# Cross attention: where two maximum steps, the next keys and the join of the maxima stand in a unit

### What is the reference?

```python
def xattn(q, kv, Wq, Wk, Wv, Wo, bo):            # q: (2, 512, 256), kv: (2, 1024, 128)
    qh = (q @ Wq).reshape(B, N, 16, 64).transpose(0, 2, 1, 3)
    kh = (kv @ Wk).reshape(B, M, 16, 64).transpose(0, 2, 1, 3)
    vh = (kv @ Wv).reshape(B, M, 16, 64).transpose(0, 2, 1, 3)
    scores = jnp.einsum('bhnd,bhmd->bhnm', qh, kh) * 64 ** (-0.5)
    attn = jax.nn.softmax(scores, axis=-1)
    out = jnp.einsum('bhnm,bhmd->bhnd', attn, vh)
    return out.transpose(0, 2, 1, 3).reshape(B, N, 1024) @ Wo + bo

x = x + attn(layernorm(x), ...)                  # self attention, window of 128
x = x + xattn(layernorm(x), ctx_512, ...)
x = x + ffn(layernorm(x), ...)                   # 32 routed and 2 shared experts
```

### What does the change do?

The eight maximum steps of the next unit move up by one: two of them stand in the first section of a unit, none alone in the last. The key product of the unit after next moves ahead of the last section, the query product behind the last maximum step, and the waits on the shared bank MISC follow that order. DVE's and ACT's orders are changed to match, and DVE takes the inverses of the sums in other places. The turned maxima go to a score bank (M_BANK, bank 2) and not to X_BANK, so the first shift stands ahead of the second score. `nmx` is laid out anew, and the join is a reduction over its last axis in place of a minimum of two tensors. POOL splits the key weights first and the query weights later. In self attention the exponential over two banks is made as two, and the mask waits for the left one alone.

```diff
@@ -165,7 +165,7 @@
         before.close()
         pT = sx("pT", [P, KB, 2, T], F32)
         acc = sx("acc", [P, B, 2, T], F32)
-        nmx = sx("nmx", [P, 2, 2, QB], F32)
+        nmx = sx("nmx", [P, QB, 2, 2], F32)
         nm = sx("nm", [P, QB, 2, XD], F32)
         m_row = sx("m_row", [P, T], F32R)
         pick = sx("pick", [P, P], F32R)
@@ -221,7 +221,7 @@
         YF_BANK, G_BANK, C_BANK, U_BANK = 0, 4, 6, 7
 
 
-        S_BANK, X_BANK, O_BANK, MISC = 0, 4, 6, 7
+        S_BANK, M_BANK, X_BANK, O_BANK, MISC = 0, 2, 4, 6, 7
         Y_BANK = 0
 
         ctx_in = sem("ctx_in")
@@ -346,6 +346,7 @@
         odd_ok = sem("odd_ok")
         s_ps = sem("s_ps")
         exp_ok = sem("exp_ok")
+        left_ok = sem("left_ok")
         mask_ok = sem("mask_ok")
         pv_done = sem("pv_done")
         y_ok = sem("y_ok")
@@ -618,15 +619,15 @@
                 for b in range(B):
                     unit = p * B + b
                     tail = last and b == 1
+                    add_exps(unit, b, 1)
                     if b == 0 and not last:
-                        split_w(p + 1, base, WQ, wq_ok, [(wx_in, p * 16 + 32), (q_ps, unit + 2)])
-                    add_exps(unit, b, 1)
+                        split_w(p + 1, base, WK, wk_ok, [(wx_in, p * 16 + 32), (k_ps, k_count(unit + 1, 1))])
                     if not first and not tail:
                         normalise(unit - 2, b)
                     add_exps(unit, b, 2)
                     add_exps(unit, b, 3)
                     if b == 0 and not last:
-                        split_w(p + 1, base, WK, wk_ok, [(k_ps, k_count(unit + 1, 1))])
+                        split_w(p + 1, base, WQ, wq_ok, [(q_ps, unit + 2)])
                     if b == 1 and not last:
                         split_wo(p + 1, base)
                     add_exps(unit, b, 4)
@@ -773,10 +774,12 @@
 
                 act.wait_ge(s_ps, unit + 1)
                 act.wait_ge(pv_done, unit + 1)
-                k0 = 0 if n // NKV else 1
                 r = 4 + 2 * (n % 2)
-                act.activation(E[:, n % 2, k0:2], banks[:, r + k0:r + 2, :].rearrange("p a (h n) -> p a h n", n=P),
-                               ACT.Exp, scale=SCALE_A).then_inc(exp_ok, 1)
+                if n >= NKV:
+                    act.activation(E[:, n % 2, 0], banks[:, r].rearrange("p (h n) -> p h n", n=P), ACT.Exp, scale=SCALE_A)\
+                        .then_inc(left_ok, 1)
+                act.activation(E[:, n % 2, 1], banks[:, r + 1].rearrange("p (h n) -> p h n", n=P), ACT.Exp, scale=SCALE_A)\
+                    .then_inc(exp_ok, 1)
 
             def copy_out(unit, n):
 
@@ -841,7 +844,7 @@
 
             def copy_m(unit):
                 act.wait_ge(nm_ps, unit + 1)
-                act.activation(m_row[:], banks[:, X_BANK], ACT.Copy).then_inc(m_ok, 1)
+                act.activation(m_row[:], banks[:, M_BANK], ACT.Copy).then_inc(m_ok, 1)
 
             def exp_x(unit, kb):
 
@@ -894,11 +897,12 @@
                     if not more:
                         high_on(2, 4)
                         high_on(3, 6)
+                    if not last:
+                        high_k(unit + 2, b, 0)
                     for kb in (6, 7):
                         exp_x(unit, kb)
                     if not last:
                         high_q(unit + 2, b)
-                        high_k(unit + 2, b, 0)
                     if more:
                         copy_m(unit + 1)
 
@@ -1116,7 +1120,7 @@
                 def mask_unit(n):
 
                     if n >= NKV:
-                        dve.wait_ge(exp_ok, b * UNITS + n + 1)
+                        dve.wait_ge(left_ok, b * (UNITS - NKV) + n - NKV + 1)
                         dve.tensor_tensor(E[:, n % 2, 0], E[:, n % 2, 0], window[:].unsqueeze(1).broadcast_to([P, REP, P]),
                                           ALU.mult).then_inc(mask_ok, 1)
 
@@ -1223,7 +1227,7 @@
             def max_x(unit, s, bank=X_BANK):
                 dve.wait_ge(mx_ps, max_count(unit, s))
                 for h in range(2):
-                    dve.tensor_reduce(nmx[:, s // QB, h, s % QB:s % QB + 1], banks[:, bank + h], AX.X, ALU.max, negate=True)\
+                    dve.tensor_reduce(nmx[:, s % QB, h, s // QB:s // QB + 1], banks[:, bank + h], AX.X, ALU.max, negate=True)\
                         .then_inc(mx_ok, 1)
 
             def join_max(unit):
@@ -1232,7 +1236,7 @@
                 dve.wait_ge(mx_ok, max_count(unit, 7))
                 if not (isinstance(unit, int) and unit == 0):
                     dve.wait_ge(nm_ps, unit)
-                dve.tensor_tensor(nm[:, :, :, 0].rearrange("p q h -> p h q"), nmx[:, 0], nmx[:, 1], ALU.min).then_inc(nm_ok, 1)
+                dve.tensor_reduce(nm[:, :, :, 0], nmx[:], AX.X, ALU.min).then_inc(nm_ok, 1)
 
             def invert_sum(unit, b, i):
                 dve.wait_ge(sum_out, unit + 1)
@@ -1243,27 +1247,31 @@
                 for b in range(B):
                     unit, nb = p * 2 + b, 1 - b
                     more = not (last and b == 1)
-                    if not first:
-                        for i in (2, 3):
-                            invert_sum(unit - 2, b, i)
-                    if more:
-                        max_x(unit + 1, 0)
-                        low_k(unit + 1, nb, 1)
-                        for s in range(1, 5):
-                            max_x(unit + 1, s)
-                    if not (first and b == 0):
-                        for i in range(2 if more else 4):
-                            invert_sum(unit - 1, nb, i)
-                    if more:
-                        max_x(unit + 1, 5)
-                        max_x(unit + 1, 6)
+                    earlier = not (first and b == 0)
+
+                    def inverses(parts):
+                        if earlier:
+                            for i in parts:
+                                invert_sum(unit - 1, nb, i)
+
+                    if not more:
+                        inverses(range(4))
+                        break
+                    max_x(unit + 1, 0)
+                    max_x(unit + 1, 1)
+                    low_k(unit + 1, nb, 1)
+                    for s in range(2, 6):
+                        max_x(unit + 1, s)
+                    inverses((0, 1))
+                    max_x(unit + 1, 6)
+                    if not last:
+                        low_k(unit + 2, b, 0)
+                    max_x(unit + 1, 7)
+                    join_max(unit + 1)
+                    inverses((2,))
                     if not last:
                         low_q(unit + 2, b)
-                    if more:
-                        max_x(unit + 1, 7)
-                        join_max(unit + 1)
-                    if not last:
-                        low_k(unit + 2, b, 0)
+                    inverses((3,))
 
             spread([(stats_ok, NT)], var2_ok, sqrt2_ok, 0, measured=True)
             dve.wait_ge(hl_ok, 2 * NT)
@@ -1640,16 +1648,16 @@
 
             def next_max(unit, b, s):
 
-                if s == 0:
-                    pe.wait_ge(m_ok, unit)
                 pe.wait_ge(mx_ok, max_count(unit, s - 1))
                 max_step(unit, b, s)
 
             def turn_max(unit):
 
                 pe.wait_ge(nm_ok, unit + 1)
+                if not (isinstance(unit, int) and unit == 0):
+                    pe.wait_ge(ex_ok, kb_count(unit - 1, KB - 1))
                 for qb in range(QB):
-                    mm = pe.transpose(banks[:, X_BANK, qb * P:(qb + 1) * P],
+                    mm = pe.transpose(banks[:, M_BANK, qb * P:(qb + 1) * P],
                                       nm[:, qb].rearrange("p h d -> p (h d)"), ident[:])
                 mm.then_inc(nm_ps, 1)
 
@@ -1705,15 +1713,20 @@
                     before_ = (p, 0) if b else (p - 1, 1)
 
 
+                    if more and earlier:
+                        next_max(unit + 1, nb, 0)
                     score(unit, b, 0)
                     if not earlier:
-                        pe.wait_ge(mx_ok, max_count(0, 7))
+                        next_max(unit + 1, nb, 0)
+                    shift(unit, 0)
                     score(unit, b, 1)
-                    shift(unit, 0)
                     shift(unit, 1)
                     if more:
-                        next_max(unit + 1, nb, 0)
-                        pe.wait_ge(k_out, k_count(unit + 1, 0))
+                        next_max(unit + 1, nb, 1)
+                        if earlier:
+                            pe.wait_ge(q_out, unit + 2)
+                        else:
+                            pe.wait_ge(k_out, k_count(1, 0))
                         k_job(pair1, nb, 1)
                     if earlier:
                         weigh_x(unit - 1, *before_, 6)
@@ -1721,12 +1734,12 @@
 
 
                     if more:
-                        next_max(unit + 1, nb, 1)
+                        next_max(unit + 1, nb, 2)
                     for kb in (2, 3):
                         score(unit, b, kb)
```

(30 more changed lines are left out.)

### What does the profiler show before the change?

The page is one execution under the profiler, slowest core; times in us unless marked ns, Lnnn a source line. Parts: engine busy times, 40 slices in busy tenths (PEclk is TensorE's granted clock), DMA queues, the critical chain, the costliest instruction groups (busy, mean ns, idle before and its releaser), DMA issues.

```text
span 871.7 us, 14545 instructions
## 1 busy us (share of the span) xinstructions
PE 817.3 (94%) x4912; PEld 541.5 (62%) x4912; DVE 562.2 (64%) x908; ACT 377.6 (43%) x586; POOL 474.9 (54%) x377
## 2 busy tenths in 40 slices
PE   4989896799999999999999999999999999999997
PEld 3746564455455554545554544977888888888885
DVE  5448677666767767676777675876555555555554
ACT  4866564244444444545444445552223232323232
POOL 5233312288878787878787887303443434434430
PEclk9989898699999999999999989999999999999999
DMA  5730002000101010101000000202324333233231
GB/s 188 209 106 27 13 26 82 1 1 25 41 25 39 24 39 24 39 24 39 22 6 20 24 25 1 76 1 91 123 88 126 105 106 126 89 121 114 97 108 49
DMA packets 34722, 54.28 MB, mean 62 GB/s; under 512 B 3776, under 2 KB 22976, under 8 KB 34560
## 3 DMA queue, kind: packets, MB, share of 16 engines
q1 hardware_dynamic: 34688, 53.83, 19.2%
HBM read 44.25 MB, written 9.57 MB: 62 GB/s over the span
## 4 chain that ended last, share of the span: by engine, by line
PE 77%; DVE 15%; issue 3%; ACT 3%; DMA 1%; POOL 0%; DVEq 0%; ACTq 0%; SPq 0%; POOLq 0%
PE banks L1980 11%; PE banks L1904 10%; PE banks L1981 10%; PE banks L1982 10%; PE banks L1686 9%; PE banks L1667 9%; DVE nmx L1226 5%; PE banks L1638 4%; PE banks L1550 3%; PE banks L1675 3%; DVE rsum L1240 2%; PE banks L1695 2%; DVE nm L1235 2%; PE banks L1652 1%; PE banks L1523 1%
## 5 line engine op out<-in xcount | busy, mean ns | idle before, releaser
L594 POOL TENSOR_TENSOR acc<-acc,pT 128x1024 f32<-128x1024 f32 x94 | 223.6, 2379 | 16.5 <-POOL acc L594 10.6
L1226 DVE TENSOR_REDUCE nmx<-banks 128x1 f32<-128x512 f32 x256 | 163.0, 680 | 78.6 <-PE banks L1638 78.6
L853 ACT ACTIVATE pT<-banks 128x1024 f32<-128x1024 f32 x128 | 124.5, 1023 | 101.1 <-PE banks L1675 92.2
L649 POOL CAST wf_h<-wf_raw 128x512 fp32r<-128x512 f32 x64 | 47.2, 738 | 168.0 <-PE banks L1904 106.4
L1686 PE MATMUL banks<-pT,v_f 128*64 128x512 f32 x512 | 127.4, 609 | 0.0
L1982 PE MATMUL banks<-nT_h,wf_l 128*128 128x512 f32 x272 | 107.1, 394 | 0.0
L1981 PE MATMUL banks<-nT_l,wf_h 128*128 128x512 f32 x272 | 107.0, 393 | 0.0
L1980 PE MATMUL banks<-nT_h,wf_h 128*128 128x512 f32 x272 | 106.3, 391 | 0.0
L1393 DVE TENSOR_TENSOR hid_l<-hid,hid_h 128x512 fp32r<-128x512 f32 x68 | 65.8, 968 | 45.7 <-ACT hid_h L970 45.7
L970 ACT ACTIVATE hid_h<-hid 128x512 fp32r<-128x512 f32 x68 | 43.1, 633 | 107.2 <-DVE hid L1389 100.8
L1374 DVE TENSOR_TENSOR gc<-c_bc,sg 128x512 f32<-128x512 f32 x62 | 43.2, 698 | 60.2 <-ACT sg L966 60.2
(11 more groups left out here) (236 smaller groups left out, 1559.9 us busy)
## 6 DMA issues: line engine op xcount, KB each, us to landing
c_bc<-comb_dram SPq DMA_DIRECT2D x31, 512.0 KB, 4.0
wf_raw<-wf_dram SPq DMA_DIRECT2D x34, 384.0 KB, 4.3
v_dram<-v_st SPq DMA_DIRECT2D x32, 256.0 KB, 3.3
v_f<-v_dram SPq DMA_DIRECT2D x16, 512.0 KB, 3.3
wraw<-wx_dram SPq DMA_DIRECT2D x8, 320.0 KB, 3.7
x_sb<-x_dram SPq DMA_DIRECT2D x2, 512.0 KB, 4.0
ctxT<-ctxT_dram SPq DMA_DIRECT2D x1, 1024.0 KB, 7.5
out_dram<-y_out SPq DMA_DIRECT2D x4, 256.0 KB, 2.5
```

The source lines that it names most:

```text
L594: pool.tensor_tensor(dst, left, this, ALU.add).then_inc(add_ok, 1)
L853: act.activation(pT[:, kb].rearrange("p h t -> p (h t)"), banks[:, r:r + 2].rearrange("p h t -> p (h t)"), ACT.Exp).then_inc(ex_ok, 1)
L1226: dve.tensor_reduce(nmx[:, s // QB, h, s % QB:s % QB + 1], banks[:, bank + h], AX.X, ALU.max, negate=True)\
```

### How long did it take before?

| | |
|---|---|
| median of 3 runs | 872.83 us (871.97 to 876.46) |
| the profiled execution | 873.5 us, its span 871.7 us |
| PE busy in the span | 817.3 us (94%) |
| DVE, ACT, POOL busy | 562.2, 377.6, 474.9 us |
| 290 to 390 us (cross attention), busy of 100 us | PE 96.75, DVE 69.46, ACT 47.96, POOL 82.26; granted clock 1.00 |
| 60 to 160 us (mostly self attention), busy of 100 us | PE 84.35, DVE 75.09, ACT 56.31, POOL 29.29; granted clock 0.93 |
| 580 to 871 us (experts), busy of 291 us | PE 284.40; granted clock 1.00 |

### What happened to the run time?

New time over old: 0.9728, so faster.

The changed kernel takes 851.35 us (850.17 to 851.46) against 872.4 us before (872.83 with one run less); the ratio is 0.9728 with a 95% interval of 0.9692 to 0.9765. The profiled execution's span is 849.6 us (871.7 before). PE is busy 807.3 us in it (95%), DVE 550.8, ACT 381.5, POOL 477.7.

A forecast was written before the change was run, and what follows sets the result against it. PE was taken to set the pace in cross attention, busy about 97 of every 100 us, so only its idle time and work count. 872.8 - 11 (join) - 3 (lone maximum step) + 1 (new waits) = 860 us, range 854 to 869.

The forecast's parts named there:

- the hold of the join: End of a cross attention unit: VectorE's join, 2.04 us beside a GpSimd addition, would not be held with one operand; 11 us gained.
- the wait of 1.50 us at the end of the unit: Cross attention: PE stands 1.50 us before the turn of the maxima, the one large wait; 11.3 us lost in 8 units.
- the price of the change of shape: Cross attention: a maximum step no longer alone saves some 0.2 us in each of 14 units, 3 us in all.
- The allowance for new waits: 1 us added to the forecast time for new small waits.
- The way to a slower kernel: Cross attention: early query product waits 1.5 us for VectorE's low half of the keys in 14 units; 21 us lost, 881 us.
- The self attention's exponential: Self attention: the halved exponential was claimed to act off PE's path; no gain was counted for it.

### Why was the prediction wrong in size?

The direction and the main cause were right; the size was not: 12.8 us were forecast (872.8 to 860) and 21 measured (851.35 us), and the low end of the range was 854. The sum had three terms: 11 us for the join of the maxima that GpSimd held up, 3 us for a maximum step that no longer stands alone, and 1 us off for new waits. It put at nothing a second wait of PE in each unit and the end of cross attention. Of the 22.1 us between the two profiles, the hold of the join was worth 10.1 in the 13 steady units (those between the second and the 15th turn of the maxima), the second wait 4.3, the step's new place 0.5, the last but one unit with the stretch behind it 5.1, and what comes ahead of the steady units 1.4; 0.7 are not assigned.

**The main cause.** In cross attention the matrix engine PE sets the pace, and it stood where VectorE came late with the maxima of the next unit. Two things made VectorE late: the join of the maxima, an operation with two operands from SBUF that was held up to the end of a running GpSimd addition (2.03 to 2.26 us in place of 0.17, in the kernel before and in the changed one with the old join), and two inverses of 0.9 us each ahead of a reduction that PE needed soon. With the join alone made a reduction of one operand the kernel before took 859.58 us in place of 872.6, 13 us less; with two inverses cut to a column as well 854.02 us, another 5.6 less. With the old join put back alone the changed kernel took 859.60 us, 8.25 more. The changed kernel at 851.35 us has PE busy in 100.00 of 100 us.

**The step that held: the hold of the join.** The prediction read from one line of 2.04 us that ended with the GpSimd addition, from the least duration of the same line (173 ns), and from a reciprocal of one operand that takes 886 to 954 ns always, that a reduction of one operand would not be held, and set 11 us for it. All 16 joins of the changed kernel take 0.172 us, 15 of them with a GpSimd addition running beside them. In the steady units the hold was worth 6 x 1.68 = 10.1 us, and the unit of the 16th join, held too, became 1.75 us shorter with the join alone changed. That 11 came out so near was in part luck: it is the 11.3 us of listed waits, of which 1.7 stood at the first turn, behind a join of 0.17 us, and stayed. The Trainium skill, "SBUF — State Buffer", section "Who interferes with whom", says that a VectorE instruction with two SBUF inputs contends with a GpSimd instruction that reads SBUF, and that a reduction on this chip never does; the traces agree, with 2.23 us against 0.17 for the same join at the same place of the same order.

**The step that failed first: the short wait that was left out.** The prediction took up only the wait of 1.50 us at the end of the unit. At the seventh maximum step PE also stood, in every unit, 0.22 us by its start times, and the step behind the wait held it 0.43 us up to the next product in place of 0.33; in the list of waits this does not stand out, because the line of PE's matmul has no bracket and only its weight load has one (0.49 us, ended by VectorE). It was worth 0.33 us in each of 13 units, 4.3 us; cutting two inverses took a unit of the kernel with the join alone from 22.74 to 22.41 us. In the changed kernel the key product stands between the sixth and the seventh maximum step, 0.89 us more for VectorE, and the inverses stand behind VectorE's reading of the sixth step and not ahead of it: the wait is gone.

**The step that failed next: the price of the change of shape.** 0.2 us in each unit, 3 us in all, were set for a maximum step that no longer stands alone. By start times the lone step did cost 0.42 us and costs 0.23 in a run. But the key product, moved from ahead of the turn to between value and maximum steps, takes 0.89 us in place of 0.80, and the turn 0.58 in place of 0.53 (0.80 and 0.53 where both waits are away): 0.14 of the 0.19 us are given back. A unit of the changed kernel takes 22.37 us, one of the kernel before with both waits taken away 22.41; that is 0.5 us in 13 units and not 3.

**The end of cross attention, which the prediction did not price.** The last but one unit and the stretch behind it, up to the first output product, became 5.1 us shorter in the two profiles (23.57 to 20.21 and 23.2 to 21.5 us). With the join alone changed they took 21.82 and 21.38 us, so that 3.6 us of it came with the join. There PE had stood 1.41 us between the last two maximum steps, then 0.62 us at the held join, and the granted clock fell to its lower level (0.50 of full speed, 1.2 in place of 2.4 GHz) for some 7 us. The clock fell there in all three profiles of kernels with the old order and the held join, for different lengths (the stretch behind took 23.2, 21.42 and 23.25 us), and in none of three with the old order and the join of one operand, though two of these had the same stand of 1.41 us just before. What decides over the fall stays open; in the first profile it began at about 518 us and the held join of that place at 518.85, so that this hold did not bring it. To move the last maximum step so that the one stand became two of 0.40 and 0.61 us changed nothing in the time (859.61 us against 859.58). In the changed kernel the first of these stands is gone and no fall is seen.

The clock can fall earlier too. In the profile of the kernel before with self attention's exponential made as two, an execution of 876.13 us, it fell behind two of the six held joins of the steady units, where PE had stood 1.5 us, and the unit behind took 24.35 or 24.36 us in place of 22.79. No profile of a kernel with the join of one operand shows a fall in the steady units. Some executions of the kernel before took 875 to 878 us; whether the clock fell so in them is not shown, since none of them was profiled.

**The allowance for new waits, 1 us, was not needed.** There are none in the steady units. The way to a slower kernel that the prediction named, the query product waiting for the low half of the keys, came close: the product starts 0.07 us after that half is done.

**The self attention's exponential was taken to act off the path.** Made as two in the kernel before it gave a ratio of 0.9966 (0.9946 to 0.9987), so that it does give something, 1 to 5 us by the interval, though 0 was set for it; the traces do not show where.

**How the two halves add.** With the new orders but the old join the kernel takes 859.60 us, with the new join but the old orders 859.58: either gives 13 us, both together 21. The new order gives PE the query product and the value products of two key blocks to do while the join is held, which hides part of the same wait (a held join costs 1.0 us there and 1.68 in the old order); but the next unit's first reductions stand behind the join in VectorE's order, so a held join makes them late too, and PE waited 0.28 us at the turn and 0.40 us at the second maximum step.

### What carries over to other kernels?

Read the waits of the engine that sets the pace from its start times and not from the list of waits alone: compare the spacing of the same instructions in two sections of a unit, and a wait of 0.2 us in each unit shows. When an operation that feeds this engine takes ten times its least duration, look at what ends with it on another engine; here a form of one operand in place of two freed it without any change of order. Price a moved product at both places, the one that it leaves and the one that it comes to, and price the last units by themselves, since the work that fills the waits in the steady ones is lacking there.

### What was not expected of the hardware?

The granted clock fell to its lower level behind a stand of PE of 1.41 us in three profiles, and stayed at 1.00 behind a stand of the same length and the same instructions in two others, with a join of one operand; in the first profile of the kernel before the fall cost about 2 us on top of the waits when it lasted from about 518 to 525 us, and in the second, where it lasted from about 517 to 520, next to nothing behind the last turn (21.42 us, with the join alone changed 21.38). Behind two stands of 1.5 us in the middle of cross attention it fell in one profile, and behind six such stands in each of two others it did not. In one kernel, two profiles of an unchanged program differ by 2.7 us in span (871.7 and 869.0 us), 1.2 of them before the first turn and 1.8 behind the last one, where the clock had fallen.
